# Decoder layer: feed-forward products from two float32r parts where three bfloat16 parts were used

## The diff under test

The values x2T and h are split into two float32r parts (4 bytes) where there were three bfloat16 parts, and the weights become float32r: gate, up and down products take two passes where they took three. One copy by ScalarE and one subtraction by VectorE go from each split, and the subtraction of the input's low part reads the PSUM bank. The split of h goes through a ring of three blocks. The conversions of the three weights are spread over ScalarE's earlier work. VectorE's `residual5` moves ahead of `hidden_low` of m = 1, and the split of the next input to m = 4.

```diff
-        wg = as_bf16(late["wg"])
-        wd = ffn[0].bitcast(BF16)[:, 0:MF * D].rearrange("p (k n) -> p k n", k=MF)
+        wg = rounded("wg", (KT, HID), ffn_at)
+        wu = rounded("wu", (KT, HID), ffn_at + 4 * KT * HID)
+        wd = rounded("wd", (MF, D), qkv_at)
...
-                        for j, part in enumerate(("x_lo", "x_mid", "x_hi")):
+                        for j, part in enumerate(("x_lo", "x_hi")):
                             for k in range(KT):
-                                i = mm(o[:], w[:, k, m * P:(m + 1) * P], parts[b % 2][part][:, k, :],
-                                       start=(j == 0 and k == 0), stop=(j == 2 and k == KT - 1))
+                                i = mm(o[:], w[:, k, m * P:(m + 1) * P], A5[b % 2][part][:, k, :],
+                                       start=(j == 0 and k == 0), stop=(j == 1 and k == KT - 1))
...
-                        for j, part in enumerate(("h_lo", "h_mid", "h_hi")):
-                            i = mm(bank[6 + t // 2][:, (t % 2) * D:(t % 2 + 1) * D], parts[b % 2][part][:, m, t * P:(t + 1) * P],
+                        for j, part in enumerate((h_lo, h_hi)):
+                            i = mm(bank[6 + t // 2][:, (t % 2) * D:(t % 2 + 1) * D], part[:, n % H_RING, t * P:(t + 1) * P],
...
+                ffn_weight(0)
                 x_out(2)
...
+                ffn_weight(1)
                 x_out(3)
...
                 output_out(0)
+                ffn_weight(2)
                 evens_out(1)
                 output_out(1)
                 exps(1)
-                ffn_weights()
...
-                    nc.scalar.copy(parts[u]["h_hi"][:, m, :], A5[u]["h"][:, m % 2, :]).then_inc(s5["h_split"].sem, 1)
-                    act.wait_ge(s5["h_rest"].sem, n + 1)
-                    nc.scalar.copy(parts[u]["h_mid"][:, m, :], A5[u]["h"][:, m % 2, :]).then_inc(s5["h_split"].sem, 1)
+                    nc.scalar.copy(h_hi[:, n % H_RING, :], A5[u]["h"][:, m % 2, :]).then_inc(s5["h_hi_out"].sem, 1)
...
-                def hidden_rest(b, m, n):
-                    u = b % 2
-                    dve.wait_ge(s5["h_split"].sem, 2 * n + 1)
-                    v.tensor_tensor(A5[u]["h"][:, m % 2, :], A5[u]["h"][:, m % 2, :], parts[u]["h_hi"][:, m, :],
-                                    ALU.subtract).then_inc(s5["h_rest"].sem, 1)
...
-                    dve.wait_ge(s5["h_split"].sem, 2 * n + 2)
-                    v.tensor_tensor(parts[u]["h_lo"][:, m, :], A5[u]["h"][:, m % 2, :], parts[u]["h_mid"][:, m, :],
+                    dve.wait_ge(s5["h_hi_out"].sem, n + 1)
+                    v.tensor_tensor(h_lo[:, n % H_RING, :], A5[u]["h"][:, m % 2, :], h_hi[:, n % H_RING, :].bitcast(F32),
                                     ALU.subtract).then_inc(s5["h_lo_out"].sem, 1)
...
-                    if b and m == 2:
+                    if b and m == 1:
+                        residual5(b - 1)
+                    elif b and m == 2:
                         norm_statistics(dve, scratch, b - 1, A5[(b - 1) % 2]["xr"], A5[(b - 1) % 2], s5, "res5")
-                    hidden_rest(b, m, n)
-                    if b and m == 3:
+                    elif b and m == 3:
                         norm5(b - 1)
+                    elif m == 4 and b < B - 1:
+                        split_low(b + 1)
                     hidden_low(b, m, n)
...
-                    if m == 1 and b:
-                        residual5(b - 1)
-                    if m == 2 and b < B - 1:
-                        split_rest(b + 1)
-                    if m == 3 and b < B - 1:
-                        split_low(b + 1)
```

More of the change, by code:

```diff
@@ L19 @@
 I32 = mybir.dt.int32
-BF16 = mybir.dt.bfloat16
+F32R = mybir.dt.float32r
 ALU = mybir.AluOpType
@@ L185, in layer @@
         v_win = sb("v_win", [P, 2, BT, D])
+        v_win_at = nc.sbuf_base - 4 * 2 * BT * D
         short = sb("short", [P, BT, D])
@@ L188, in layer, with rounded @@
         arena = sb("arena", [P, 30624])
+        arena_at = nc.sbuf_base - 4 * 30624
+        def rounded(name, shape, offset):
+            return nc.alloc_sbuf_tensor_at(name, [P] + list(shape), F32R, offset=offset)
         const_shapes = {n: a.shape[1] for n, a in shape_constants().items() if n not in LATE_CONST}
@@ L193, in layer @@
         levels = const["levels"][:, :].rearrange("p (k c) -> p k c", k=LEVELS - 1)
-        late = carve(v_win[:, :, :, :].rearrange("p two t c -> p (two t c)"), {
+        late_sizes = {
             "dft": (2, 4 * P), "idft": (4, HALF), "xq_w": (KT, D), "xkv_w": (KT, 2 * D), "xo_w": (KT, D),
-            "not_dc": (2, XH), "is_dc": (2, XH), "dc_row": (1, P),
-            "ffn_int": (2, KT * HID), "wg": (KT * HID // 2,)})
+            "not_dc": (2, XH), "is_dc": (2, XH), "dc_row": (1, P)}
+        ffn_at = v_win_at + 4 * sum(a * n for a, n in late_sizes.values())
+        late_sizes["ffn_int"] = (2, KT * HID)
+        late = carve(v_win[:, :, :, :].rearrange("p two t c -> p (two t c)"), late_sizes)
         dft, idft, xq_w, xkv_w, xo_w = (late[n] for n in ("dft", "idft", "xq_w", "xkv_w", "xo_w"))
@@ L202, in layer @@
         qkv_w = sb("qkv_w", [P, KT, 3 * D])
+        qkv_at = nc.sbuf_base - 4 * KT * 3 * D
         ffn = [late["ffn_int"][:, 0, :], late["ffn_int"][:, 1, :], qkv_w[:, :, :].rearrange("p k n -> p (k n)")]
-        as_bf16 = lambda w: w.bitcast(BF16)[:, 0:KT * HID].rearrange("p (k n) -> p k n", k=KT)
-        wg = as_bf16(late["wg"])
-        wd = ffn[0].bitcast(BF16)[:, 0:MF * D].rearrange("p (k n) -> p k n", k=MF)
+        wg = rounded("wg", (KT, HID), ffn_at)
+        wu = rounded("wu", (KT, HID), ffn_at + 4 * KT * HID)
+        wd = rounded("wd", (MF, D), qkv_at)
         stats = sb("stats", [P, BT, NG, 3, H])
@@ L222, in layer @@
         g1x_w = carve(arena, {"g1x_w": (KT, GH)}, at=B * NJ * D)["g1x_w"]
-        wu = as_bf16(arena[:, 29600:30624])
         g1s_w = sb("g1s_w", [P, GH])
@@ L1631, in layer @@
         A5 = []
-        for at, sg_at, h_at, split_at, xr_at, y_at, ln_at in ((2048, 4608, 9216, 19816, 10240, 0, 5632),
-                                                             (6144, 11264, 12288, 13312, 17920, 24424, 25448)):
-            a5 = carve(arena, {"x2T": (KT, L), "x_hi": (KT, L // 2), "x_mid": (KT, L // 2), "x_lo": (KT, L // 2)}, at=at)
+        for at, sg_at, h_at, xr_at, y_at, ln_at in ((2048, 4608, 9216, 10240, 0, 5632),
+                                                   (6144, 11264, 12288, 17920, 24424, 25448)):
+            a5 = {n: rounded(f"{n}{len(A5)}", (KT, L), arena_at + 4 * (at + i * KT * L)) for i, n in enumerate(("x_hi", "x_lo"))}
             a5.update(carve(arena, {"sg": (2, L)}, at=sg_at))
             a5.update(carve(arena, {"h": (2, L)}, at=h_at))
-            a5.update(carve(arena, {"h_hi": (MF, L // 2), "h_mid": (MF, L // 2), "h_lo": (MF, L // 2)}, at=split_at))
             a5.update(carve(arena, {"xr": (TT, D)}, at=xr_at))
@@ L1641, in layer @@
             A5.append(a5)
[L1642 to L1645, removed]
+        H_RING = 3
+        h_hi, h_lo = (rounded(n, (H_RING, L), arena_at + 4 * (19816 + i * H_RING * L)) for i, n in enumerate(("h_hi", "h_lo")))
+        s5 = signals(5, {"x_turned5": 2, "hi_out": 2, "lo_out": 2, "gate_mm": 6, "up_mm": 6,
+                         "gate_silu": 6, "h_out": 6, "h_hi_out": 6, "h_lo_out": 6,
                          "y5_mm": 1, "res5": 2, "ln_st": 9, "ln_rs": 1, "y_out": 4, "stored_even": 16, "stored_odd": 16}, ())
@@ L1887, in turn @@
                     else:
-                        pe.wait_ge(s5["rest_out"].sem, s5["rest_out"].at(b, 0))
+                        pe.wait_ge(s5["lo_out"].sem, s5["lo_out"].at(b, 0))
                     for k in range(KT):
@@ L1898, in gates @@
                         pe.wait_ge(s4["res4"].sem, s4["res4"].at(1, 2))
-                    elif n == 1:
-                        pe.wait_ge(s5["rest_out"].sem, s5["rest_out"].at(0, 2))
                     elif n == 2:
@@ L1905, in gates, with down @@
                             pe.wait_ge(s5["h_out"].sem, n - 1)
-                        for j, part in enumerate(("x_lo", "x_mid", "x_hi")):
+                        for j, part in enumerate(("x_lo", "x_hi")):
                             for k in range(KT):
-                                i = mm(o[:], w[:, k, m * P:(m + 1) * P], parts[b % 2][part][:, k, :],
-                                       start=(j == 0 and k == 0), stop=(j == 2 and k == KT - 1))
+                                i = mm(o[:], w[:, k, m * P:(m + 1) * P], A5[b % 2][part][:, k, :],
+                                       start=(j == 0 and k == 0), stop=(j == 1 and k == KT - 1))
                         i.then_inc(s5[done].sem, 1)
-                def down(b, m):
+                def down(b, m, n):
                     if m == 0 and b:
@@ L1918, in down @@
                     for t in range(TT):
-                        for j, part in enumerate(("h_lo", "h_mid", "h_hi")):
```

(30 more changed lines are left out.)

## What the kernel has to compute

```python
DIM = 256
HIDDEN = 768
SCALE = 1.0 / 127.0
w_gate = jax.random.randint(k_g, (HIDDEN, DIM), -127, 128, dtype=jnp.int32)
w_up = jax.random.randint(k_u, (HIDDEN, DIM), -127, 128, dtype=jnp.int32)
w_down = jax.random.randint(k_d, (DIM, HIDDEN), -127, 128, dtype=jnp.int32)
...
# y = (silu(x @ (w_gate/127).T) * (x @ (w_up/127).T)) @ (w_down/127).T ; out = layernorm(x + y)
```

## Baseline

| | us |
|---|---|
| time, median of 3 (664.70 to 665.05) | 664.91 |
| span of the profiled execution | 663.7 |
| TensorE matmul busy (PE) | 570.7 (86%) |
| TensorE weight load busy (PEld) | 409.4 (62%) |
| VectorE busy (DVE) | 464.9 (70%) |
| ScalarE busy (ACT) | 281.7 (42%) |
| PE busy in 556.0 to 583.0 | 22.83 of 27.00 |
| PE busy in 583.0 to 609.6 | 25.42 of 26.60 |
| PE busy in 609.6 to 636.2 | 24.28 of 26.60 |
| PE busy in 636.2 to 664.0 | 15.98 of 27.80 |

### One profiled run, no edit

The page is one execution under the profiler, slowest core; times in us unless marked ns, Lnnn a source line. Parts: engine busy times, 40 slices in busy tenths (PEclk is TensorE's granted clock), DMA queues, the critical chain, the costliest instruction groups (busy, mean ns, idle before and its releaser), DMA issues.

```text
span 663.7 us, 16965 instructions
## 1 busy us (share of the span) xinstructions
PE 570.7 (86%) x7446; PEld 409.4 (62%) x7446; DVE 464.9 (70%) x898; ACT 281.7 (42%) x510; POOL 118.1 (18%) x102
## 2 busy tenths in 40 slices
PE   4886889898998999887998867799999799879983
PEld 1454567676767667765544445688888665446542
DVE  1986857867786787854859999364266875676674
ACT  1766545433452344332365542333322545444541
POOL 1001520250061016000011223353000000000000
PEclk9898979999999999987999888799999899989998
DMA  6600710330051014120421117100000000000001
GB/s 182 222 3 2 232 55 4 122 105 4 8 178 44 4 34 129 35 99 34 172 84 32 33 32 243 32 1 0 1 1 1 1 0 1 1 32 1 33 21 44
DMA packets 26536, 37.50 MB, mean 57 GB/s; under 512 B 4641, under 2 KB 13602, under 8 KB 26463
## 3 DMA queue, kind: packets, MB, share of 16 engines
q1 hardware_dynamic: 26463, 36.42, 17.1%
HBM read 34.31 MB, written 2.10 MB: 55 GB/s over the span
## 4 chain that ended last, share of the span: by engine, by line
PE 20%; DVE 17%; ACT 6%; issue 6%; POOL 1%; POOLq 0%; DVEq 0%
PE bank L1805 6%; PE bank L1787 3%; PE bank L1862 2%; DVE arena L2502 2%; DVE arena L2509 2%; PE bank L1876 2%; ACT arena L2192 2%; ACT arena L2194 1%; DVE arena L2279 1%; PE bank L1908 1%; DVE arena L149 1%; ACT short L2098 1%; DVE arena L2318 1%; PE bank L1808 1%; PE bank L690 1%
## 5 line engine op out<-in xcount | busy, mean ns | idle before, releaser
L298 DVE SCALAR_TENSOR_TENSOR arena<-bank,conv_w,arena 128x511 f32<-128x511 f32 (+2 forms) x72 | 53.1, 746 | 17.3 <-ACT arena L457 14.0
L1523 POOL COPY arena<-v_win 128x256 f32<-128x256 f32 x32 | 20.2, 660 | 171.7 <-PE bank L775 171.7
L2055 ACT COPY arena<-bank 128x512 f32<-128x512 f32 x40 | 23.3, 584 | 56.0 <-PE bank L1805 37.1
L1805 PE MATMUL bank<-v_win,arena 128*128 128x256 f32 x192 | 46.0, 389 | 0.0
L1920 PE MATMUL bank<-v_win,arena 128*128 128x256 bf16 x288 | 36.1, 277 | 8.3 <-DVE arena L2522 7.3
L1190 ACT COPY arena<-bank 128x512 f32<-128x512 f32 x40 | 21.7, 589 | 48.2 <-PE bank L901 48.2
L1805 PEld LDWEIGHTS bank<-v_win,arena 128*128 128x128 f32 x192 | 37.3, 196 | 5.6 <-issue 0.4
L1787 PE MATMUL bank<-v_win,arena 128*128 128x256 f32 x128 | 33.5, 425 | 7.7 <-DVE arena L2348 4.4
L775 PE MATMUL bank<-arena 128*32 128x128 f32 x512 | 35.7, 409 | 4.9 <-ACT arena L1140 3.1
L1908 PE MATMUL bank<-arena,v_win 128*128 128x512 bf16 x144 | 35.9, 386 | 3.8 <-DVE arena L2502 1.7
L1920 PEld LDWEIGHTS bank<-v_win,arena 128*128 128x128 bf16 x288 | 28.1, 99 | 17.1 <-DVE arena L2522 8.2
(11 more groups left out here) (284 smaller groups left out, 1345.0 us busy)
## 6 DMA issues: line engine op xcount, KB each, us to landing
arena<-in_toep_w SPq DMA_DIRECT2D x32, 256.0 KB, 3.0
arena<-in_toep_l SPq DMA_DIRECT2D x32, 256.0 KB, 3.9
arena<-in_xT SPq DMA_DIRECT2D x12, 512.0 KB, 4.7
arena<-in_x SPq DMA_DIRECT2D x4, 512.0 KB, 4.0
arena<-in_ctx SPq DMA_DIRECT2D x4, 512.0 KB, 4.2
out<-arena SPq DMA_DIRECT2D x4, 512.0 KB, 2.9
qkv_w<-in_qkv_wT SPq DMA_DIRECT2D x1, 768.0 KB, 5.4
v_win<-in_w_gateT SPq DMA_DIRECT2D x1, 768.0 KB, 4.7
```

Of the source, the lines that this page charges most:

```text
L298: return nc.vector.scalar_tensor_tensor(out=acc[:, j:L], in0=src[:, 0:L - j], scalar=conv_w[:, m, CONV_K - 1 - j:CONV_K - j], in1=acc[:, j:L],
L1805: i = mm(oo, src[:, k, f * P:(f + 1) * P], w[:, k, :], start=(k == 0), stop=(k == KT - 1 and f > 0))
L2055: nc.scalar.copy(dst(i), bank[RING_FIRST + n % RING].rearrange("p (t c) -> p t c", c=dst(i).shape[-1]))\
```

## Timing with the edit

New time over old: 0.940, so faster.

The changed kernel takes 624.00 us (median of 4 runs, 623.68 to 628.95) against 664.98 us before (median of 4, lowest 664.70). One of the four executions before took 1867.66 us and is left out of the ratio; the other three lie between 664.70 and 665.05 us. The ratio is 0.940, with a 95% interval of 0.936 to 0.945: 41 us less by the medians.

The account below looks back on a forecast made before the run. TensorE's matmuls were taken to bound the feed-forward stage. 24 steps save 15 us (slow loads) to 31 us (fast), borders 4 us, tail and conversions about 3 us; likeliest sum 25 us, so 640 us, range 630 to 652 us.

Parts of the forecast that it names:

- TensorE sets the pace: Feed-forward stage: TensorE's matmuls set the time, one step in the middle of a batch row lasting 3.90 us.
- a little shorter: Feed-forward stage: the VectorE and ScalarE chain, two casts and three VectorE operations of 0.69 us, takes slightly less than TensorE's step.
- The two border waits of 4.2 us: Between batch rows: the only place where TensorE waits for the residual, 4.2 us for two borders.
- What the borders bring, about 4 us: Borders between batch rows: an earlier residual takes perhaps 1 to 2 us from each of three, 4 us in the sum.
- The weight load in `down`, 194 ns each: In `down`: float32 loads of 194 ns may set the matmul spacing, making 8 x 194 ns = 1.55 us.
- its two cases: Weight loads in `down`: slow ones make 1.55 us and save 15 us over 24 steps; fast ones 0.87 us and 31 us.
- A float32r matmul streams about as fast as a bfloat16 one: Gate and up matmuls: float32r streams a column as fast as bfloat16, so they cost 8 x 216 ns = 1.73 us.
- The forecast's way to end slower: Feed-forward matmuls: float32r at float32's 240 ns per 256 columns, step 5.2 us, kernel about 690 us; chance of slower 0.14.
- VectorE's chain stays below TensorE's: Feed-forward stage after the change: the chain falls to some 2.0 us a step, about 2.7 us with norm work, under TensorE's.
- The residual earlier: Batch row borders: the residual comes earlier, which takes perhaps 1 to 2 us from each of three borders.
- The conversions moved off the start of the stage: Start of the feed-forward stage: moving them, together with the last split in the tail, brings about 3 us.

## Afterwards

### Why the prediction was wrong

The changed kernel ends 41 us earlier (624.0 against 665.0 us). The main cause is that two limits that stood one behind the other were both lowered. In the kernel before, the time of a middle batch row of the feed-forward stage, 26.66 us, was set by the loop in which VectorE and ScalarE hand the hidden values to each other for the three-part split. TensorE's matmuls would have needed almost as long, 24.3 us (six steps of 3.90 us and 0.87 us for the transpositions). With TensorE's passes alone cut from three to two, the middle rows stayed at 26.66 us, the stage took 122.4 us where it had taken 125.0 us, and the kernel took 663.8 us in one execution, where the kernel before on the same chip spread from 662.7 to 671.0 us. With the whole change but three float32r passes, a row took 25.7 us, the stage 117.3 us and the kernel 651.4 us; it had begun the stage 6.4 us earlier than the kernel before, a lead that it had already at 440 us, ahead of all that the change touches. With both, a row takes 17.5 us and the stage 86.2 us.

- **"TensorE sets the pace", and the chain is "a little shorter": wrong, and this is the step that failed.** The forecast compared TensorE's 3.90 us per step with the chain's plain step of 3.35 us, and left out that the residual, the norm and the next input's split lie in the same loop. They add 26.66 - 6 x 3.35 = 6.6 us a row. So over a whole row the chain is the longer of the two, 26.7 against 24.3 us, although TensorE is the slower one in a plain step. The chain of waits of a middle row held no TensorE piece. The two border waits of 4.2 us were read as a cost beside TensorE's work. They were the sign that something else set the row: with a third of the passes gone they and the other waits for VectorE grew, the residual's from 7.3 to 13.9 us over the three borders.
- **What the borders bring, about 4 us: too small.** The forecast saved TensorE's step and then 1 to 2 us at each border. Before, a middle row followed the chain, so it fell from 26.66 us to what TensorE now needs, 6 x 2.77 + 0.87 = 17.5 us. That is 9.1 us, of which the shorter step explains 6 x 1.13 = 6.8 us; the rest, 2.3 us, are TensorE's waits. The first row lost 14.1 us, twice its six shorter steps: TensorE's time without work in it fell from 6.6 to 1.3 us. Over the stage the saving is 38.7 us, 27 for the steps and 12 for the rest, where the forecast had 4 us for borders and 3 for the conversions and the tail.
- **The weight load in `down`, 194 ns each: wrong as a spacing.** A float32r load does last 188 ns, against 98 ns for a bfloat16 one. But the loads overlap, and the matmuls of 256 columns follow each other every 115 ns. `down` costs 0.92 us a step, not 1.55 us. Over 24 steps that is 15 us between its two cases, and the forecast stayed near the dearer one: 18 of its 25 us were for the steps, where 24 x 1.13 = 27 us went. These 9 us are the largest part of the 16 us by which it missed. Some 5 us more are what the borders and the rest of the stage gave beyond the forecast's 7, and 2.3 us came from outside the change. The Trainium skill, page "TensorE: Matmul & The Clock Gate", section "Weight-path perf modes", says that the fast weight load is on for 128 weights of a type that is not FP32; the 188 ns against 98 ns would fit float32r being taken for FP32 there, which no run here shows, and no time hangs on it here.
- **A float32r matmul streams about as fast as a bfloat16 one: right, with 7% off.** It took 231 ns at 512 columns and 115 ns at 256, where the same kernel with two bfloat16 parts showed 216 and 109 ns and ended at 619.2 us. A float32 product of 256 columns in the cross-attention's output projection is two records (64 for 32 products). Back to back sixteen of them take 3.45 us, 216 ns each, 431 ns a product: four times the 108 ns of a bfloat16 matmul and 3.7 times the 115 ns of a float32r one. The Trainium skill, page "FP8 and Floating Point Precision", section "TensorE Precision Notes", says that true FP32 takes four passes through the array; the ratio to bfloat16 agrees. The forecast's way to end slower, float32r at the pace of a float32 record, did not come. Its 240 ns was busy time per record, a little above the spacing of 216 ns, and half a product.
- **VectorE's chain stays below TensorE's: right in the middle rows, not in the first.** After, the chain of a middle row is TensorE from end to end, and VectorE is busy for 13.5 of 17.5 us. In the first row, where the end of the cross-attention is interleaved, the chain from 547.3 to 566.4 us runs through VectorE, ScalarE and GpSimd.
- **The residual earlier: right, and small.** With the residual put back behind the low part of h and the rest as changed, the feed-forward stage of the profiled execution took 88.5 us against 86.2 us, 2.3 us more. The kernel's 627.1 us was measured where the kernel before took 668.0 and not 665.0 us, and its ratio to the kernel before is 0.940, like that of the changed kernel, so the total neither shows this gain nor denies it.
- **The conversions moved off the start of the stage: at most 0.7 us.** Before, they ran from 514.0 to 518.2 us while ScalarE had nothing else until 524.1 us, and it was idle for 5.9 us behind them. The start of the stage came 0.7 us earlier against the work ahead of it, and the forecast had allowed some 3 us for this and the tail together. This is read from the traces and was not tried alone.
- **2.3 us came from outside the change.** They were there at 440 us, in code that the diff leaves as it was, and are 2.3 of the 3.1 us by which the stage began earlier. Other kernels with the same code up to there differed by up to 7 us, so they are not counted for the change.

### What to carry to other kernels

Before a saving on the busiest engine is counted, follow the chain of waits over one whole period of the loop, with its odd steps, and see whether that engine stands in it. A busy share of 90% or more and a few long waits at a border fit an engine that only runs along behind another's chain. Where two limits lie within a tenth of each other (here 26.7 and 24.3 us a row), cutting either one brings little and cutting both brings much more than the two together: 0 and 0.9 us a middle row against 9.1 us, 2.6 and 7.7 us of the stage against 38.7 us. And take the cost of a weight load from the spacing of the matmuls behind it, not from the duration of the load.

### What the runs showed of the hardware

Float32r matmuls cost a little over a quarter of a float32 product here (115 against 431 ns at 256 columns, both back to back at a granted clock of 1.00) and 7% more than bfloat16; their weight loads last twice as long as bfloat16 ones (188 against 98 ns) without setting the spacing at 256 columns.

TensorE's granted clock followed its waits. In the two middle rows of the kernel with two passes and the old split it was 0.88, with TensorE busy for 19.8 and 19.3 of 26.6 and 26.7 us. It was 0.50 from 582 to 587 us, behind three microseconds (579 to 582) in which TensorE did nothing. The changed kernel had 1.00 in its full row (window, its length, then TensorE, weight load, VectorE, ScalarE, GpSimd busy, granted clock, DMA share, GB/s):

```profile
583.40:600.90 17.50, 17.50 (x106) 15.40 (x105) 13.53 (x30) 8.29 (x14) 1.38 (x1) 1.00 0.09 31
```

A mean of 0.88 is a mix of the two levels, 1.2 and 2.4 GHz, and here the lower one fell into rows that TensorE did not set, so that it cost nothing: in the kernel before, one middle row had 0.94 and the other 1.00, and both took 26.66 us.
